# Graph layer on one core: first sweep reordered, top-k selection and its row lists rebuilt

### What is the reference?

```python
xn = _layernorm(x, axis=-1)
x = x + gnn(node_type, xn, src, dst, edge_weight, edge_attr) + mix(xn[None])[0]
# gnn: segment_sum(embed[node_type][src] * (edge_attr @ W_dist + b) * cut, dst), then [xn, agg] @ W_comb
# mix: q softmax over the 32 of a head, k softmax over all nodes; context = k v^T; out = context q; rmsnorm
...
# ffn on z = _layernorm(x):
weights = (jnp.einsum('bsd,do->bso', z, wr) + br)[..., 0]
_, idx = jax.lax.top_k(weights, k)          # k = 25000
sel_idx = idx[:, :k - 1]
h = gelu(z[sel_idx] @ w1 + b1); y = (h @ w2 + b2) * weights[sel_idx]
x = x + z + scatter(y)
```

### Which lines change?

First sweep: the key exponential on ScalarE comes before the normalisation of the next block; the softmax denominator becomes column 257 of the accumulated product; the reciprocals of the layer-norm pair go; the destination row of an edge tile is spread by two bf16 products with broadcast columns instead of a VectorE diagonal and one f32 product; the edge ends are copied for four tiles at once, which then waits for the gathers of two tiles before; statistics and Newton steps are interleaved.

Between the sweeps: new constants. Second sweep: the feed-forward weights are loaded in its last steps, and ScalarE casts them there.

Selection: scores are formed in fewer operations and no longer after the output stores; limits come by exclusive-or from a table of units; equal and greater rows are ranked in one pass; each block of 512 rows has one one-hot (128 + 3 wide, read at four shifts) and four products of 10 columns by 128, with 7 blocks built per step; ScalarE copies the banks out; 25 products place them.

```diff
@@ edge tile and sums on TensorE, first sweep
-                    mm(psum[7][:, 0:P], ones[:], diag[:, k], True, True).then_inc(dst_row, 1)
+                    mm(psum[7][:, 0:P], dst_hl[:, 0, bass.ds(t.n, 1)].to_broadcast([P, P]), ident_b[:], True, False)
+                    mm(psum[7][:, 0:P], dst_hl[:, 1, bass.ds(t.n, 1)].to_broadcast([P, P]), ident_b[:], False, True).then_inc(dst_row, 1)
...
-                        ins = mm(psum[4][:, 0:C], e_n[...], xr[0:n, b.ring(4), j], j == 0, j == J - 1)
+                        ins = mm(psum[4][:, 0:C + 1], e_n[...], xr[0:n, b.ring(4), j, 0:C + 1], j == 0, j == J - 1)
@@ VectorE, first sweep
-                    v.scalar_tensor_tensor(denom, denom, decay[:, kb:kb + 1], row_sum[:, kb:kb + 1], ALU.mult, ALU.add)
-                    v.scalar_tensor_tensor(acc, acc, decay[:, kb:kb + 1], psum[4][:, 0:C], ALU.mult, ALU.add).then_inc(acc_step, 1)
+                    v.scalar_tensor_tensor(acc[:, 0:C + 1], acc[:, 0:C + 1], decay[:, kb:kb + 1], psum[4][:, 0:C + 1], ALU.mult, ALU.add).then_inc(acc_step, 1)
...
-                    v.tensor_scalar(diag[:, k], ident[:], dst_f[:, bass.ds(t.n, 1)], None, ALU.mult).then_inc(edge_cols, 1)
...
-                    v.reciprocal(pq[:, 5], pow_in[:, kq, 0]).then_inc(scale_step, 1)
-                    v.reciprocal(rms[:, cols], pow_out[:, k, 1])
+                    v.tensor_tensor(root_a[:, kr], pow_in[:, kr, 1], pow_out[:, kr, 1], ALU.mult).then_inc(scale_step, 1)
...
-                    v.scalar_tensor_tensor(goal[:, k4:k4 + 1], lead[:, k, 1:2], lead[:, k, 2:3], slot_c[:, k4:k4 + 1], ALU.mult, ALU.add).then_inc(lead_step, 1)
+                    v.tensor_tensor(goal[:, k4:k4 + 1], lead[:, k, 1:2], slot_c[:, k4:k4 + 1], ALU.max).then_inc(lead_step, 1)
...
+                t = s + 3
+                if t.ring(4) == 0 and t.within(NT):
+                    for u in (t - 2, t - 1):
+                        wait(dve, kinds_in[u.ring(4)], t.of(16, 4))
+                        wait(dve, slots_in[u.ring(4)], t.of(16, 4))
+                    g = 2 if t.is_last(NT - 1) else 4
+                    v.tensor_copy(end_c[:, 0:g], ends[:, :, bass.ds(t.n, g)].rearrange("p a g -> p g a")).then_inc(ends_ready, 1)
@@ ScalarE, first sweep: the four normalisations of block s + 1 move from before the copy of `merged` to after this:
                     sc.activation(decay[:, k:k + 1], run_max[...], ACT.Exp, bias=neg_max[:, k:k + 1]).then_inc(exp_ready, 1)
+                    for j in range(J):
+                        ins = sc.activation(xr[0:n, k4, j, 0:C], x_r[0:n, k4, j], ACT.Identity, scale=pow_out[...], bias=pair[...])
@@ weights of the feed-forward layer, on SyncE in the second sweep (before: after it), cast by ScalarE at its end
+                if ld.i is None and ld.base == NB:
+                    sp.dma_start(st_w1, a["L0_ffn_w1"].rearrange("(k p) n -> p k n", p=P)).then_inc(ffn_in, 16)
+                    sp.dma_start(st_w2, a["L0_ffn_w2"].rearrange("(k p) n -> p k n", p=P)).then_inc(ffn_in, 16)
@@ VectorE, selection
             dve.wait_ge(factors_ready, NB)
-            for k in range(2):
-                dve.wait_ge(o_stored[k], 16 * (NB // 2))
...
-                    v.tensor_tensor(cand3, unit3, key.to_broadcast([P, 3]), ALU.bitwise_or).then_inc(t_step, 1)
-                    v.tensor_tensor(fl3, cand3, mask.to_broadcast([P, 3]), ALU.bitwise_xor).then_inc(t_step, 1)
...
+            for n in range(15):
+                count_below(fl3)
+                if n:
+                    chain(v.tensor_tensor(fk, fk, take, ALU.bitwise_xor))
+                if n < 14:
+                    chain(v.tensor_tensor(next3, units[:, n + 1], fk.to_broadcast([P, 3]), ALU.bitwise_xor))
+                dve.wait_ge(t_total, n + 2)
+                chain(v.scalar_tensor_tensor(take3, psum[7][:, 0:3], few, units[:, n], ALU.is_lt, ALU.mult))
+                chain(v.tensor_reduce(take, take3, AX.X, ALU.max))
+                if n < 14:
+                    chain(v.tensor_tensor(fl3, next3, take.to_broadcast([P, 3]), ALU.bitwise_xor))
...
-                v.tensor_tensor(hot_l[:, k], t_lane[:, bass.ds(pr * (2 * J), 2 * J)].unsqueeze(2).to_broadcast([P, 2 * J, P]),
-                                iota_h[:, 0:P].unsqueeze(1).to_broadcast([P, 2 * J, P]), ALU.is_equal).then_inc(hotl_ready, 1)
+            for at in range(0, NB, PACE):       # PACE = 7
+                chain(v.tensor_tensor(d[:, :, 0], rel_v[...], iota_c[...], ALU.is_equal))
+                v.tensor_tensor(d[:, :, 1], d[:, :, 0], v_k[...], ALU.mult)
+                v.tensor_tensor(hot_w[:, at:at + n, 0:P + 3], lane0[:, at:at + n].unsqueeze(2).to_broadcast([P, n, P + 3]),
+                                iota_w[:, 0:P + 3].unsqueeze(1).to_broadcast([P, n, P + 3]), ALU.is_equal).then_inc(hot_made, 1)
@@ TensorE, selection
-                for h in range(2):
-                    for j in range(J):
-                        ins = mm(psum[1 + q][:, bass.ds(at + h * 3 * REL, 3 * REL)], hot_l[:, k, h * J + j],
-                                 hot5[...].rearrange("p o k r -> p (o k r)"), j == 0, j == J - 1)
+            for b in range(NB):
+                if b % PACE == 0:
+                    pe.wait_ge(hot_made, b // PACE + 1)
+                o = psum[b // 16][32 * (b % 4):32 * (b % 4) + 2 * REL, b // 4 % 4 * P:(b // 4 % 4 + 1) * P]
+                for k in range(4):
+                    ins = mm(o, hot_d[:, 4 * b + k].rearrange("p c r -> p (c r)"), hot_w[:, b, 3 - k:3 - k + P], k == 0, k == 3)
+            pe.wait_ge(placed, 1)
+            for g in range(GROUPS):             # 25
+                pe.wait_ge(lists_out, g // 4 + 1)
+                ins = mm(psum[7][:, 0:LISTED], lists[:, g // 4, g % 4], place[:, g], g == 0, g == GROUPS - 1)
```

More of the change, by code:

```diff
@@ L188, in graph_layer @@
         bn = la(8, 6)
-        pair = la(2, 12, 8)
+        pair = la(2, 7, 8)
         pow_in = la(2, 2, 8)
@@ L268, in graph_layer @@
         idx_b = lb(4, J, dt=I32)
+        GROUPS = -(-NB // 4)
+        WIDE = P + J
+        PACE = 7
         lt = Layout()
@@ L273, in graph_layer @@
         t_cmp3 = lt(3, COLS)
[L274 to L282, removed]
-        t_fi = lt(NB, dt=I32)
[L284 to L292, removed]
+        m2 = lt(2, COLS)
+        s2 = lt(2 * NB)
+        blk_in = lt(2 * NB)
+        blk_ex = lt(2 * NB)
+        gt_rank = lt(NB)
+        eq_rank = lt(J, NB)
+        t_sel = lt(J, NB)
+        upto = lt(J, NB)
+        below = lt(4, 3, NB, dt=F16)
+        jk = lt(4, NB, dt=F16)
+        v_k = lt(COLS, dt=F16)
+        rank0 = lt(NB)
+        rank0_i = lt(NB, dt=I32)
+        lane0 = lt(NB, dt=F16)
+        rank_k = lt(4, NB, dt=I32)
+        t_first = lt(4 * GROUPS)
+        t_fi = lt(NB, dt=I32)
+        rel_k = lt(4, NB)
+        valid_k = lt(4, NB)
+        rel_v = lt(COLS)
+        t_rr = lt(COLS)
+        hot_d = lt(COLS, 2, REL, dt=F16)
+        hot_w = lt(NB, WIDE, dt=F16)
+        assert lt.at <= front_b, (lt.at, front_b)
+        lt.at = max(lb.at, 24960)
+        lists = lt(-(-NB // 16), 4, P, dt=F16)
+        place_at = lt(GROUPS)
+        place = lt(GROUPS, LISTED, dt=F16)
         pad_far = lt(LISTED)
@@ L828, in step_b @@
                     ins.then_inc(o_ready, 1)
+                if s.i is None and s.base == NB + 2:
+                    act.wait_ge(ffn_in, 32)
+                    sc.copy(w1_s[:, 0], st_w1)
+                if s.i is None and s.base == NB + 3:
+                    sc.copy(w2_s[:, 0], st_w2).then_inc(ffn_upper, 1)
             run_steps(act, -1, LAST_B, *LOOP_B, step_b)
             sc.preload_act_table(ACT.Gelu_apprx_tanh)
-            act.wait_ge(ffn_in, 32)
-            sc.copy(w1_s[:, 0], st_w1)
-            sc.copy(w2_s[:, 0], st_w2).then_inc(ffn_upper, 1)
+            act.wait_ge(t_counts, 1)
+            for q in range(-(-NB // 16)):
+                ins = sc.activation(psum[q][:].rearrange("p (j r) -> p j r", r=P), ident[:].unsqueeze(1).to_broadcast([P, 4, P]), ACT.Copy, scale=0.0)
+            ins.then_inc(banks_clear, 1)
+            for q in range(-(-NB // 16)):
+                n = min(4, GROUPS - 4 * q)
+                act.wait_ge(bank_full, q + 1)
+                sc.copy(lists[:, q, 0:n], psum[q][:, 0:n * P].rearrange("p (j r) -> p j r", r=P)).then_inc(lists_out, 1)
             def step_c(s):
@@ L910, in _ @@
             chain(v.tensor_copy(dst_c, ei[:, 1]))
+            v.tensor_copy(ident_b[:], ident[:])
+            chain(v.tensor_scalar(ei[:, 0], ends[:, 0], 0xFF00, None, ALU.bitwise_and))
+            chain(v.tensor_scalar(ei[:, 1], ends[:, 0], 0xFF, None, ALU.bitwise_and))
+            v.tensor_copy(dst_hl[:, 0], ei[:, 0])
+            chain(v.tensor_copy(dst_hl[:, 1], ei[:, 1]))
             def hot(t, k, used):
@@ L943, in step_a @@
             def step_a(s):
+                p = s + 1
+                root = p.ring(2) == 0 and p.within(NB)
+                kr, turns, built = p.ring(4) // 2, p.of(3, 2), p.of(2, 2)
                 b = s - 3
```

(100 more changed lines are left out.)

350 lines of the change are left out of this document (149 added, 201 removed).

### What did one profiled run look like?

One profiled execution on the slowest core, in us unless ns is written; L12 is line 12 of the kernel. 1 busy time (PEld: TensorE's weight loads), 2 busy tenths in 40 slices (PEclk: granted clock), 3 DMA queues, 4 the chain that ended last, 5 costly groups with the idle time before them and its releaser, 6 DMA issues.

```text
span 3035.3 us, 73449 instructions
## 1 busy us (share of the span) xinstructions
PE 2652.1 (87%) x18108; PEld 1967.2 (65%) x18108; DVE 2381.8 (78%) x8022; ACT 1541.9 (51%) x4183; POOL 1844.2 (61%) x1496
## 2 busy tenths in 40 slices
PE   5599999999979999999999715489999999999997
PEld 1366666666658888888888613256666666666665
DVE  7588888888849999999999877466766667676673
ACT  0377777777737888888888800032323323233231
POOL 1366666666658888888888510246565665656663
PEclk7699999999989999999999955599999999999999
DMA  8865666666659999999999630023232222322221
GB/s 268 95 172 169 169 167 172 172 172 170 167 144 219 244 249 247 247 238 247 248 246 244 171 50 0 21 56 76 72 78 76 75 75 71 78 74 77 75 72 47
DMA packets 336449, 433.30 MB, mean 143 GB/s; under 512 B 179629, under 2 KB 257774, under 8 KB 336254
## 3 DMA queue, kind: packets, MB, share of 16 engines
q1 hardware_dynamic: 204382, 290.33, 31.7%
q0 software_dynamic: 106624, 128.86, 22.2%
q10 hardware_dynamic: 25376, 13.31, 2.4%
HBM read 251.42 MB, written 155.23 MB: 134 GB/s over the span
## 4 chain that ended last, share of the span: by engine, by line
PE 38%; DVE 26%; issue 19%; ACT 8%; DMA 5%; DVEq 4%; POOL 0%; ACTq 0%; SPq 0%; POOLq 0%
PE bank L1423 37%; DVE area L1151 4%; ACT area L827 3%; DVE area L1130 3%; ACT area L755 2%; DMA area<-area 2%; DVE area L1140 2%; DVE area L958 2%; DVEq L455 2%; DVE area L1205 1%; DMA slot_tab<-area 1%; DVEq L454 1%; PE bank L1465 1%; DVE area L1369 1%; DVE area L1118 1%
## 5 line engine op out<-in xcount | busy, mean ns | idle before, releaser
L641 POOL DMA_INDIRECT area<-agg_tab,area x392 | 625.2, 1595 | 117.5 <-issue 91.2
L842 ACT ACTIVATE area<-bank,b_c 128x512 f32<-128x512 f32 x392 | 269.5, 687 | 722.8 <-PE bank L1423 722.8
L1423 PE MATMUL bank<-area,w_s 128*128 128x512 bf16 x2352 | 520.1, 381 | 41.9 <-DMA area<-area 40.9
L1423 PE MATMUL bank<-w_s,area 128*128 128x256 bf16 x4704 | 521.4, 273 | 0.0
L1423 PEld LDWEIGHTS bank<-w_s,area 128*128 128x128 bf16 x4704 | 460.3, 98 | 63.5
L672 POOL DMA_INDIRECT area<-layer_out,area x196 | 207.2, 1057 | 457.3 <-issue 227.6
L1423 PEld LDWEIGHTS bank<-area,w_s 128*128 128x128 bf16 x2352 | 227.7, 98 | 323.5 <-issue 46.2
L1423 PE MATMUL bank<-area 128*128 128x256 f32 (+5 forms) x1678 | 336.0, 318 | 67.8 <-DVE area L916 25.6
L1423 PEld LDWEIGHTS bank<-area 128*128 128x128 f32 (+3 forms) x1678 | 247.5, 167 | 140.2 <-issue 65.2
L1423 PE MATMUL bank<-wc_s,area 128*128 128x256 bf16 (+1 forms) x2352 | 276.5, 275 | 17.5 <-DVE area L1130 17.5
L608 POOL DMA_INDIRECT agg_tab<-area x98 | 159.4, 1627 | 214.1 <-issue 185.8
(11 more groups left out here) (291 smaller groups left out, 5179.5 us busy)
## 6 DMA issues: line engine op xcount, KB each, us to landing
area<-in_x SPq DMA_DIRECT2D x194, 512.0 KB, 5.1
xs_tab<-area SPq DMA_DIRECT2D x98, 512.0 KB, 2.9
area<-xs_tab SPq DMA_DIRECT2D x98, 512.0 KB, 6.8
layer_out<-area SPq DMA_DIRECT2D x97, 512.0 KB
agg_tab<-area ACTq DMA_DIRECT2D x1, 12800.0 KB, 60.3
area<-agg_tab,area POOLq DMA_INDIRECT x392
area<-layer_out,area POOLq DMA_INDIRECT x196
area<-row_tab,area POOLq DMA_INDIRECT x196
```

Of the source, the lines that this page charges most:

```text
L641: g.indirect_dma_start(x_r[:, k, j], None, agg_tab, bass.IndirectOffsetOnAxis(ap=idx_b[:, k, j:j + 1], axis=0), bounds_check=TABLE - 1, co ...
L842: sc.activation(h_f[:, m % 4], psum[2 + m % 4][:], ACT.Gelu_apprx_tanh, bias=b1_c[:, m:m + 1]).then_inc(h_act, 1)
L1423: return t_.matmul(o, lhs, rhs, start=first, stop=last)
```

### How long did it take before?

| | |
|---|---|
| time, median of 3 | 3036.52 us (3035.53 to 3038.94) |
| profiled execution | 3037.05 us, span 3035.3 us |
| PE busy | 2652.1 us, 87% |
| DVE busy | 2381.8 us, 78% |
| ACT busy | 1541.9 us, 51% |
| POOL busy | 1844.2 us, 61% |
| chain that ended last | PE 38%, DVE 26%, issue 19%, ACT 8%, DMA 5% |

### Did it help?

Change in run time: -5.2%.

The changed kernel took 2879.98 us (median of four, 2878.95 to 2881.01) against 3037.16 us before: ratio 0.9482, 95% interval 0.947 to 0.9493, or 157 us less. Its profiled execution took 2879.14 us, with a span of 2877.4 us.

A forecast was written before the change was run, and what follows sets the result against it. First sweep: no engine alone the limit; selection: one chain of VectorE and a slow TensorE. 3036.5 - 75 (selection) - 44 (first sweep) + 8 (given back), about 2925 us; 8 times in 10 between 2875 and 2970 us.

The forecast's parts named there:

- the step on the list products: Selection: 784 products at 101 ns bound by TensorE; half left at 110 to 150 ns, VectorE hidden; gains 20 to 36 us.
- The step on the first sweep: First sweep: VectorE loses about 0.9 us a block, TensorE holds the period near 7.2 us; gains 0.45 us times 98, 44 us.
- The moved normalisation: First sweep, risk: it delays the transposes; with the grouped copy 0.9 us more a block, 3057 us; slower at all: 0.04.
- The other risk: First sweep: grouped copy waits for gathers just issued; with the moved normalisation 0.9 us more a block, 88 us; slower: 0.04.
- The diagonal: First sweep: VectorE no longer builds it, 0.28 us a block, part of its roughly 0.9 us a block less.
- The search: Selection: each of 15 rounds loses one 0.39 us operation and about three small ones from its chain; about 14 us gained.
- The store wait and the scores: Selection: the 5.1 us wait for the output stores goes, and shorter scoring saves about 6 us more.
- the ranks: Selection: one rank pass for two, over 98 numbers instead of 392, saves about 10 us.
- the placing: Selection: the merging of parts and the placing after the last product save about 10 us.
- What goes back: Ends of the sweeps: constants, weight casts and weight loads cost about 8 us.

### Why the time came out inside the range and below the forecast

The forecast was 2925 us, in a range of 2875 to 2970 us; 2880 us was measured. The direction and both places of the gain were right, the sum was 45 us short: 111 us forecast, 157 us measured. Inside the range it came out partly by luck, since the step on the list products failed and the one on the first sweep left out half of its cause.

**Main cause.** Two gains of about equal size, 94.5 us in the selection and about 81 us in the first sweep, less some 17 us given back around the sweeps. In the selection 83.0 us of one-hots and list products became 26.4 us, because TensorE's products no longer take their addresses from a loop's register and VectorE builds far less. In the first sweep a block fell from 7.71 to 6.89 us, because ScalarE's new order and the shorter chains of VectorE came together.

**The step on the list products failed.** It said: 784 products at 101 ns, so TensorE is the limit; half as many are left at 110 to 150 ns; 20 to 36 us gained, with VectorE hidden behind TensorE. There were 392 products before and 392 after, in the windows of both traces. Before, 83.0 us went into them, 212 ns each, because they stood in a hardware loop and took addresses from its register. With the loop written out and nothing else changed, the kernel before took 3011.3 us instead of 3038.1, eight products took 0.38 us instead of 1.31, and the stretch 56.2 us. After the change a product costs 37.5 ns and VectorE is the limit, with 14 batches of 1.58 us and 4.3 us for a reciprocal that was moved there from the scores. So 83.0 us became 26.4: about 27 us from the addresses, about 30 us from VectorE, which builds 131 columns a block instead of 512. For those columns the forecast of 15 us was right (15.5 us busy), but they do not hide behind TensorE. Nor did the form of the products matter: 392 products of the exchanged form added in batches, with 128 weight columns, cost no time (2875.1 us, ratio 0.9479 against 0.9482), at 33 ns a product.

**The step on the first sweep named one of two causes, and its size was too small.** It took 0.45 us a block, 44 us, from VectorE's shorter work, with TensorE holding the period near 7.2 us. The block went from 7.71 to 6.89 us, 80 us in all, although TensorE is now the chain; the 7.2 us had no row behind it, for TensorE was busy only 90.25 us in 13 blocks before, 6.9 us each. The forecast left out the order of ScalarE, where the copy of the merged messages stood behind four normalisations of 2.07 us and TensorE waited 0.62 us a block for it. With the old order put back in the changed kernel it took 2938.4 us, 7.46 us a block; with the new order alone the kernel before took 3014.0 us, 7.53 us a block. So VectorE's shorter work (with the rest of the change in this sweep) brings 0.25 us alone and the order 0.18 us alone (0.24 us over all 98 blocks), but both bring 0.82 us together: in the old order TensorE still waits for ScalarE's copy, with the old VectorE work the chain is VectorE's. The moved normalisation, which the forecast counted as a risk, is needed for more than half of the gain. The other risk, the copy of the edge ends that waits for gathers, showed as 2.8 us of VectorE's waiting between 400 and 500 us, beside a chain that is TensorE's for 95%. The diagonal, which the forecast counted as a gain of VectorE, was none: with diagonal and f32 product back the kernel took 2881.9 us. Which of the other shortened operations matter was not tried.

**The search** gained 15.2 us where about 14 were forecast, but by another sum. The 0.39 us taken for one operation of a round was a mean over 15 of which 14 took 0.16 us and one 3.60 us. That one stood still while GpSimd subtracted the weights; with a second operation that took 1.35 us instead of 0.16, the search lost 4.6 us there. The change moved that work into the end of the second sweep, where two VectorE operations took 3.53 and 3.73 us instead of 0.17. So about 10.6 of the 15.2 us come from the shorter rounds, less than the 14 forecast, and 4.6 us from a stall that moved. Held back until the search, the same work cost the selection 5.8 us and gave the sweep 5.3, and the time stayed (2875.3 us, ratio 0.9479 against 0.9482). The Trainium skill, page "SBUF — State Buffer", section "SBUF: two separate sides", says that a VectorE operation with two SBUF inputs and a GpSimd operation that reads SBUF lock each other out of a shared port pair for the whole instruction. The rows of the operations with two inputs agree.

**Scores, ranks, placing.** The store wait and the scores gained 11.0 us (11 forecast), the ranks 8.7 (10 forecast), the placing 3.1 where about 10 were forecast. The first two sizes agree by luck: 4.3 us of the scores' work and 6.1 us of small one-hots only moved into the list stretch, so that the scores with the wait really gained about 6.7 us and the ranks about 2.6. The placing one-hots, 25 operations in 6.10 us, and the 25 products in 4.27 us stand one after the other. The prediction had neither as a term.

**What goes back** was put at 8 us. It was 3.8 us between the sweeps, 10.4 in the second sweep (of which the stall beside GpSimd took at least 5.3) and 6.7 ahead of the first sweep; 3.5 us came back in the third. The rest of the second sweep's growth, with 2 MB of weights loaded in it, was not tried.

### What carries over to other kernels?

Count the instructions of a stretch in the trace before dividing its time by them: 784 products were assumed here and 392 ran. Look at single durations where a mean looks odd: 0.39 us was 14 times 0.16 us and once 3.60. Small products in a hardware loop can cost their addresses and not themselves; write them out before changing their form. Where several engines are each near 90% busy, doing one part alone shows only a fraction of what the parts bring together (0.18 of 0.82 us a block here) and undoing it alone shows more (0.57 us), so test both directions. Check also whether a stage that became shorter only handed work to its neighbour.

### What did the runs show of the hardware?

- Register addresses: eight products with 128 weight columns and 15 columns moving took 1.31 us inside a turn of the loop and 0.38 us written out, both at a granted clock of 0.50.
- Products that change the group of 32 rows after every 4: 37.5 ns each; after every 16: 82 ns, both with 10 weight columns, 128 columns moving and a clock of 0.50. At 1.00 the second took 42 ns.
- Alternating products of 10 and of 128 weight columns: about 330 ns a pair, against 33 ns a product in batches of 28, both at a clock of 0.50. The cause is open.
- VectorE beside GpSimd: operations with two tensor inputs took 3.53, 3.73 and 3.60 us instead of 0.16 or 0.17 us, each ending when GpSimd's subtraction ended; the counts beside them, with one tensor input and 392 columns, kept their 0.62 us, but one on 3 integers with one tensor input took 1.35 us instead of 0.16.
- The granted clock: in the layout that changes the group after every 16 products TensorE no longer paused between batches and was granted 1.00 after more than 5 us; in the one that changes it after every 4 it paused 0.53 us in every 1.58 and stayed at 0.50. The lack of pauses does not explain it by itself: with the exchanged products added in batches TensorE ran for 12.84 us without a pause, and with the two forms alternating for 130 us, and both stayed at 0.50. What raised the clock in the one case stays open.
